# A graph attention and expert kernel: the attention bias added to x in the first stage and the sums kept in DRAM

### What does this kernel compute?

```python
def gnn(x_normed, ...):
    ...
    out = segment_sum(h_src * attn[..., None], dst, num_segments=n)
    return out.reshape(n, H * D) + bias

x = x + gnn(_layernorm(x), W, a_src, a_dst, edge_W, edge_b, bias, edge_attr_3, edge_index)
x = x + ffn(_layernorm(x)[None], Wr, br, ln_g, ln_b, W1, b1, W2, b2)[0]
```

### Which lines change?

In `prepare`, after TensorE has transposed a group of x and VectorE has taken its statistics, VectorE adds the bias to the group in place (the first six of the seven groups, 42 tiles), and SyncE stores the sums to a new table `xb` in DRAM. `attend` loads its first seven groups (42 tiles) from `xb` and adds no bias to them; the last two groups (7 tiles) are loaded from x and get the bias as before. Two pairs of semaphores that were used once each are merged (`hi_made`, `counted`), ScalarE's cutting of the edge attributes, which overwrites part of the first two groups of x, now waits for their stores, and SyncE waits for all six stores at the end of `prepare`.

```diff
+BIASED = (GROUPS - 1) * GT
+BARE = FIRST.index(BIASED)
...
@@ prepare
+        x_group = lambda i: x_all[:, i * GT * IN:(i + 1) * GT * IN].rearrange("p (k i) -> p k i", k=GT)
...
+            def biased_rows(i):
+                sp.wait_ge(x_biased, i + 1)
+                sp.dma_start(d.xb[i * GT * P:(i + 1) * GT * P, :].rearrange("(k p) i -> p k i", p=P), x_group(i)).then_inc(xb_stored, 16)
+
             tables(0)
+            biased_rows(0)
             tables(1)
+            biased_rows(1)
             tables(2)
...
             attributes(0)
+            biased_rows(2)
             tables(3)
...
             attributes(1)
+            biased_rows(3)
             tables(4)
...
             attributes(2)
+            biased_rows(4)
             tables(5)
             attributes(3)
+            biased_rows(5)
             for n in range(6, len(cuts)):
                 tables(n)
+            sp.wait_ge(xb_stored, 16 * (GROUPS - 1))
             sp.wait_ge(t_loaded, 16)
...
             def first_part(g):
 
                 act.wait_ge(tiles_gathered, 16 * 3 * SG)
-                act.wait_ge(xT_made, 2 * GT)
-                act.wait_ge(stats, 2 * GT)
+                act.wait_ge(xb_stored, 16 * 2)
...
+            def add_bias(i):
+                if i == 0:
+                    dve.wait_ge(small_loaded, 16 * 14)
+                dve.wait_ge(stats, (i + 1) * GT)
+                dve.wait_ge(xT_made, (i + 1) * GT)
+                nc.vector.tensor_tensor(x_group(i), x_group(i), c.gnn_bias[:, :].unsqueeze(1).to_broadcast([P, GT, IN]), ALU.add).then_inc(x_biased, 1)
...
             for i in range(1, GROUPS):
                 deviations(i)
                 for k in range(GT):
...
+                    if k == 3:
+                        add_bias(i - 1)
                     if i + 1 < GROUPS:
                         statistics(i + 1, k)
@@ edges, loads of the first three groups of attend
-                sp.dma_start(c.x2[b][:, 0:TILES[b], :], d.x[FIRST[b] * P:FIRST[b + 1] * P, :].rearrange("(k p) i -> p k i", p=P)).then_inc(c.x_loaded[b], 16)
+                sp.dma_start(c.x2[b][:, 0:TILES[b], :], d.xb[FIRST[b] * P:FIRST[b + 1] * P, :].rearrange("(k p) i -> p k i", p=P)).then_inc(c.x_loaded[b], 16)
@@ attend
-                sp.dma_start(rows_of(i), d.x[group(i), :].rearrange("(k p) i -> p k i", p=P)).then_inc(x_loaded[i % XB], 16)
+                sp.dma_start(rows_of(i), (d.xb if i < BARE else d.x)[group(i), :].rearrange("(k p) i -> p k i", p=P)).then_inc(x_loaded[i % XB], 16)
...
             def add_bias(i):
-
+                if i < BARE:
+                    return
...
             def add_rows(i):
                 dve.wait_ge(mean_made, i + 1)
-                dve.wait_ge(biased, i + 1)
+                if i < BARE:
+                    dve.wait_ge(x_loaded[i % XB], 16 * (i // XB + 1))
+                else:
+                    dve.wait_ge(biased, i - BARE + 1)
@@ program
+        d.xb = nc.dram_tensor("xb", [BIASED * P, IN], F32)
```

More of the change, by code:

```diff
@@ L122, in prepare @@
     with ExitStack() as ctx:
-        (consts_made, zeros_made, w_loaded, small_loaded, hi_loaded, hi_tile_made, hi_row_made, val_in_psum, below_made, counted,
-         t_capped, j_made, t_made, t_stored, t_loaded, wa_made, wa_copied, stats, merged, var_made, sd_made, rs_made, sums_made,
+        (consts_made, zeros_made, w_loaded, small_loaded, hi_loaded, hi_made, val_in_psum, below_made, counted,
+         j_made, t_made, t_stored, t_loaded, wa_made, wa_copied, stats, merged, var_made, sd_made, rs_made, sums_made,
          xT_made, xT_copied, h_made, h_copied, zeros_stored, tiles_gathered, rel_made, src_made, turned,
-         turned_back, derived, links_made, ends_same, cut, rests) = semaphores(
-            nc, ctx, "p_consts", "p_zeros", "p_w", "p_small", "p_hi", "p_hitile", "p_hirow", "p_val", "p_below", "p_counted",
-            "p_tcap", "p_j", "p_tmade", "p_tstored", "p_tloaded", "p_wa", "p_wacopied", "p_stats", "p_merged", "p_var", "p_sd", "p_rs",
+         turned_back, derived, links_made, ends_same, cut, rests, x_biased, xb_stored) = semaphores(
+            nc, ctx, "p_consts", "p_zeros", "p_w", "p_small", "p_hi", "p_himade", "p_val", "p_below", "p_counted",
+            "p_j", "p_tmade", "p_tstored", "p_tloaded", "p_wa", "p_wacopied", "p_stats", "p_merged", "p_var", "p_sd", "p_rs",
             "p_sums", "p_xT", "p_xTcopied", "p_h", "p_hcopied", "p_zerost", "p_tilegat", "p_rel", "p_srcf",
-            "p_turned", "p_back", "p_derived", "p_links", "p_endsame", "p_cut", "p_rests")
+            "p_turned", "p_back", "p_derived", "p_links", "p_endsame", "p_cut", "p_rests", "p_xbiased", "p_xbst")
         rows_stored, lists_stored, rel_stored, prev_loaded = c.rows_stored, c.lists_stored, c.rel_stored, c.prev_loaded
@@ L342, in _ @@
             pe.sem_inc(h_made, 2)
-            pe.wait_ge(hi_row_made, 1)
+            pe.wait_ge(hi_made, 2)
             for b in range(2):
@@ L455, in _ @@
             dve.wait_ge(hi_loaded, 16)
-            nc.vector.tensor_scalar(hi_tile.bitcast(I32), hi_row.bitcast(I32), 7, None, ALU.logical_shift_right).then_inc(hi_tile_made, 1)
-            dve.wait_ge(hi_tile_made, 1)
-            nc.vector.tensor_tensor(val_row, hi_tile.bitcast(I32), iota_t, ALU.add).then_inc(hi_row_made, 1)
+            nc.vector.tensor_scalar(hi_tile.bitcast(I32), hi_row.bitcast(I32), 7, None, ALU.logical_shift_right).then_inc(hi_made, 1)
+            dve.wait_ge(hi_made, 1)
+            nc.vector.tensor_tensor(val_row, hi_tile.bitcast(I32), iota_t, ALU.add).then_inc(hi_made, 1)
             def statistics(i, k):
@@ L536, in _ @@
             dve.wait_ge(counted, SG)
-            nc.vector.tensor_scalar(t_col, t_col, float(PAIRS - 1), None, ALU.min).then_inc(t_capped, 1)
-            dve.wait_ge(t_capped, 1)
+            nc.vector.tensor_scalar(t_col, t_col, float(PAIRS - 1), None, ALU.min).then_inc(counted, 1)
+            dve.wait_ge(counted, SG + 1)
             nc.vector.tensor_tensor(j_col, slot_id, t_col, ALU.subtract).then_inc(j_made, 1)
```

### Where does the old version spend its time?

One profiled execution on the slowest core, in us unless ns is written; L12 is line 12 of the kernel. 1 busy time (PEld: TensorE's weight loads), 2 busy tenths in 40 slices (PEclk: granted clock), 3 DMA queues, 4 the chain that ended last, 5 costly groups with the idle time before them and its releaser, 6 DMA issues. The chain is left out here.

```text
span 2158.4 us, 38592 instructions
## 1 busy us (share of the span) xinstructions
PE 2021.2 (94%) x11571; PEld 1616.9 (75%) x11571; DVE 1538.7 (71%) x3628; ACT 1283.8 (59%) x3507; POOL 1290.9 (60%) x1224
## 2 busy tenths in 40 slices
PE   7799999999999999999999766899999999999997
PEld 6566676666666666666666556799999999999996
DVE  6389999999999999999999797644444444444442
ACT  4688888787887887878878654533333323233332
POOL 2377777777777777777777300255555555555553
PEclk9899999999999999999999955999999999999998
DMA  9665556555565565555655686522222222222221
GB/s 261 203 193 173 171 173 176 170 172 169 169 178 171 169 179 170 169 169 170 177 171 166 211 295 224 38 36 40 35 40 35 39 37 38 38 36 40 35 40 23
DMA packets 164107, 280.47 MB, mean 130 GB/s; under 512 B 36736, under 2 KB 115361, under 8 KB 163778
## 3 DMA queue, kind: packets, MB, share of 16 engines
q0 software_dynamic: 66720, 149.75, 29.6%
q1 hardware_dynamic: 88618, 121.01, 17.5%
q10 hardware_dynamic: 8568, 7.25, 1.0%
HBM read 240.94 MB, written 36.97 MB: 129 GB/s over the span
## 5 line engine op out<-in xcount | busy, mean ns | idle before, releaser
L660 POOL DMA_INDIRECT arena<-h_tab,src x880 | 860.3, 978 | 315.0 <-issue 248.6
L1613 ACT ACTIVATE arena<-psum,arena 128x128 f32<-128x128 f32 x840 | 240.1, 368 | 519.1 <-PE psum L1563 519.1
L826 PE MATMUL psum<-arena 128*128 128x256 f32 x1760 | 479.9, 396 | 1.2 <-issue 1.2
L847 PE MATMUL psum<-arena 128*128 128x264 f32 x1760 | 475.9, 394 | 1.0 <-DVE arena L938 1.0
L1563 PEld LDWEIGHTS psum<-arena 128*128 128x128 f32 x3360 | 393.9, 193 | 7.5 <-issue 2.2
L1563 PE MATMUL psum<-arena 128*128 128x128 f32 x3360 | 394.4, 276 | 1.8 <-DVE arena L1635 1.8
L847 PEld LDWEIGHTS psum<-arena 128*128 128x128 f32 x1760 | 321.6, 190 | 96.4 <-issue 46.0
L826 PEld LDWEIGHTS psum<-arena 128*128 128x128 f32 x1760 | 318.9, 191 | 82.8 <-issue 39.1
L1579 PE MATMUL psum<-arena 128*128 x1680 | 379.8, 379 | 0.0
L1525 POOL DMA_INDIRECT out_rows<-arena,src x105 | 212.7, 2026 | 247.4 <-DVE arena L1648 244.3
L1579 PEld LDWEIGHTS psum<-arena 128*128 128x128 f32 x1680 | 311.1, 190 | 38.0
(11 more groups left out here) (222 smaller groups left out, 1849.5 us busy)
## 6 DMA issues: line engine op xcount, KB each, us to landing
arena<-rel_list SPq DMA_DIRECT2D x110, 512.0 KB
arena<-in_W SPq DMA_DIRECT2D x16, 1024.0 KB, 12.2
arena<-h_tab,src POOLq DMA_INDIRECT x880
arena<-ea_slots SPq DMA_DIRECT2D x440, 27.0 KB
arena<-in_x SPq DMA_DIRECT2D x12, 896.0 KB, 8.5
h_tab<-arena SPq DMA_DIRECT2D x6, 924.0 KB, 9.3
out_rows<-arena SPq DMA_DIRECT2D x5, 896.0 KB, 5.0
xn<-arena ACTq DMA_DIRECT2D x5, 896.0 KB, 6.6
```

Source lines behind the costliest of these rows:

```text
L660: pool.indirect_dma_start(rows[:, s % RING, k, :], None, d.h_tab[:, :], bass.IndirectOffsetOnAxis(ap=c.src[:, s * U + k:s * U + k + 1], ax ...
L826: last = nc.tensor.matmul(ps[:, HDT + x, y * UE:(y + 1) * UE], hj[:, (s // 2 * 2 + y) % HJ, x * P:(x + 1) * P], oht[:, half % OT, (u + y) ...
L847: last = nc.tensor.matmul(ps[:, AGG + a % 2, 0:HS], oh[:, a % OH, k, :], rows[:, a % RING, k, :], start=(k == 0), stop=(k == U - 1))
L1613: last = nc.scalar.activation(hT[:, b, h * P:(h + 1) * P], ps[:, UP + 2 * b + half, h % 4 * P:(h % 4 + 1) * P], ACT.Gelu, bias=b1_now[:, b ...
```

### How fast was the old version?

| what | value |
|---|---|
| time, median of 3 runs | 2156.29 us (2153.3 to 2157.64) |
| profiled execution, its own time | 2160.19 us |
| its span in the trace | 2158.4 us |
| TensorE busy | 2021.2 us (94%) |
| VectorE busy | 1538.7 us (71%) |
| ScalarE busy | 1283.8 us (59%) |
| `prepare` | ends at about 84 us |
| `attend` | about 1239 to 1324 us |
| DMA share, 0 to 20, 20 to 40, 40 to 60, 60 to 80 us | 0.96, 0.91, 0.68, 0.85 |
| a store of 924 KB to `h_tab`, issue to landing | 9.3 us (median) |

### Faster or slower?

Run time stayed within half a per cent, up by 0.35%.

The changed kernel takes 2164.16 us (median of 9 runs, 2160.96 to 2166.19) against 2156.29 us before: the ratio is 1.0035, with a 95% interval of 1.0025 to 1.0046. It is slower by about 7.9 us. The later stage gained what was forecast; the first stage lost more than twice the gain.

The account below looks back on a forecast made before the run. VectorE was taken to pace the late stage until ScalarE limits it at 8.69 us per group, TensorE to bound the edge stage between. Sum: 2156.3 - 7 (late stage) + 4 (first stage) = 2153.3 us, range 2147.5 to 2160.

Parts of the forecast that it names:

- The gain of the later stage: In `attend`: seven of nine bias sums leave VectorE, 12.3 of 14.4 us, and 7 us come back before ScalarE limits.
- The two terms of the 7 us: In `attend`: 5.2 us from groups 0 to 3, before ScalarE limits; 1.8 us from four periods shrinking to 8.7 us.
- the price of the stores in the first stage: In `prepare`: 5.5 MB more on transfers four fifths busy and a closing wait; stage end and next gathers 2 to 3 us later.
- Together 4 us lost: In the first stage: VectorE's sums and the stores to `xb`, taken together, cost 4 us.
- the prediction's new waits: In the first stage: sums wait for TensorE's transposes and delay the next statistics; SyncE closes only after the last store lands.
- The sums, priced at 1 to 2 us: In the first stage: six VectorE sums of 2 us mostly hide; half a microsecond lost in some groups, 1 to 2 us.
- The strongest way to be slower: First stage: waits stall ScalarE and TensorE 1.5 us in five groups, stores delay next stage 5 us: 2162 us; slower 0.16.

### Why was the prediction wrong?

The prediction was 2153.3 us, from 7 us gained in the later stage and 4 us lost in the first. The kernel takes 2164.2 us.

**The gain of the later stage was right in mechanism and in its total.** It was argued that VectorE loses 12.3 us of sums, but that ScalarE, only half a microsecond per group behind, would then set a period of 8.69 us and let 7 us come back. The period after the change is 8.69 us, the stage is 6.8 us shorter, and with the sums kept in the first stage and no stores the kernel was 6.4 us faster than before. The two terms of the 7 us were less exact than their sum: 5.2 us were expected before ScalarE sets the pace and 1.8 us in the four periods behind, and the traces have 5.7 and 1.1 us, because two of those four periods were at 8.69 us already. That these two misses cancel is luck.

**The step that failed is the price of the stores in the first stage**, given as 2 to 3 us, in "Together 4 us lost" with 1 to 2 us for VectorE's sums. Measured, the stores cost 14.3 us (2164.2 us for the whole change, 2149.8 us with the sums alone and nothing stored), and that is the main cause of the slower kernel. The gathers of the next stage, expected 2 to 3 us later, began 16.6 us later. The cost has two parts of about equal size, of which the prediction had put the first at nothing and the second at a third of its size:

- A wait that the prediction never weighed. The change makes ScalarE's first cut of the edge attributes wait for the stores of groups 0 and 1, because later steps overwrite those rows. The second store was ready at 36.7 us but stood behind two tables of 0.9 MB each, and the issue of the second table took 6.3 us; it was issued at 43.7 us and landed 11.0 us later. ScalarE waited 7.3 us for it, TensorE stood for 8.5 us, and everything behind moved by 9 to 10 us. With room of their own for the overwriting data, and all sums and stores left, the kernel took 2157.6 us, 6.5 us less. With the two stores only issued ahead of the tables it took 2158.1 us, 6.1 us less. The line was in the diff, and the prediction's new waits are those of VectorE's sums and the one at the end of the stage; it did not ask when this store would land. The trace of the kernel before would have said it roughly: its first two tables, issued at 35.3 and 35.7 us, landed at 47.3 and 50.0, while ScalarE made the cut at 45.96, so a store behind both could not be expected before 50.0, 4 us past the cut.
- The stores' transfers, which cost the remaining 7.8 us, where 2 to 3 were forecast for all. The prediction took the transfers' mean share of four fifths as room. But SyncE issues in a fixed order and stands still until the first attributes are ready, so the stores of groups 2 to 5 all went out after that, between the tables, and the queues were full (310 to 335 GB/s, from 70 to 100 us) until after the last table. With four stores issued before that standstill the kernel took 2151.9 us, against 2155.6 us for the kernel before beside it: about 2 us above what the sums alone would give, so nearly the whole price lay in where the stores stand.

The split into 6.5 and 7.8 us is by subtraction (2164.2 - 2157.6 and 2157.6 - 2149.8), with about 3 us of uncertainty on each. The starts of the first gather, which are other numbers, divide alike: 102.8 us after the change, 94.2 with the wait gone, 86.5 with the stores gone too. Less the 6.4 us of gain, the 14.3 us are the measured loss of 7.9.

The sums, priced at 1 to 2 us, cost about nothing: with them alone ScalarE's last copy came 0.2 us later. VectorE's wait for TensorE's transposes was real (15.1 us over five sums in the changed kernel), but VectorE had that time. They delayed ScalarE in the middle of the stage, by 1.8 us at the first cut, and that was made up by its end.

**The strongest way to be slower** was given as sums that stall the engines by about 1.5 us in each of five groups and stores that delay the next stage by 5 us, 2162 us, and slower by over 0.2% had a chance of 0.16. It came nearest in size but for half the wrong reason: the stall was there, once and on a store's landing, not in every group on a sum.

### What carries over to other kernels?

Price every wait that a change adds by the time at which its last releaser lands. For a store, look at what stands ahead of it in the issue order: here that put off the issue by 7 us, and the landing came another 11 us later. A mean transfer share below one is no room for more stores: look for the stretch that is idle, and check that the issuing engine's program reaches the new store before or in it. Work moved onto an engine that waits can be as good as free (here 12 us of sums cost 0.2 us), so judge compute and transfers of one change apart.

### What did the runs show of the hardware?

- When the queues are full the issue itself takes long. Of two tables of the same size, the one issued at 35.78 us took 0.37 us to issue and the next, at 37.34 us, 6.34 us; SyncE's six issues of stores to `xb` took 2.8 us in the median (0.6 to 3.4). An engine that issues in order passes this delay on to everything behind: the second store, ready at 36.7 us, was issued at 43.7.
- Transfers of one queue landed in the order of issue, 2.2 to 2.8 us apart where they stood close. In the changed kernel the first table, first store, second table, second store and third table were issued at 35.8, 36.2, 37.3, 43.7 and 46.8 us and landed at 47.5, 49.7, 52.4, 54.7 and 57.5. The time from issue to landing said little about the place in the order: the second store took 11.0 us behind two tables, and ahead of all tables 9.2 us in one kernel and 12.2 us in another, while its issue moved from 43.7 to 37.0 and 35.2 us. The Trainium skill ("DMA: Bandwidth & Descriptors", section "Queues, rings and completion order") says that on each DMA engine the descriptors of a queue are consumed in ring order, though completion need not be; the landings agree with the first half, and none of them came out of order.
- TensorE's clock followed the standstill. After the 8.5 us without work, in the stretch from 55 to 60 us, the granted clock of the changed kernel was 0.50, the lower of its two levels (1.2 GHz), and four matmuls of the projection took 2.13 us where the four ahead of the standstill had taken 1.06. In the kernel before it was 1.00 in that stretch.
